# Two feature chunks of a later batch in each pass of the key loop, in place of one

**Trace summary.** The page is one execution under the profiler, slowest core; times in us unless marked ns, Lnnn a source line. Parts: engine busy times, 40 slices in busy tenths (PEclk is TensorE's granted clock), DMA queues, the critical chain, the costliest instruction groups (busy, mean ns, idle before and its releaser), DMA issues.

```text
span 1215.5 us, 20227 instructions
## 1 busy us (share of the span) xinstructions
PE 1079.1 (89%) x5929; PEld 861.3 (71%) x5930; DVE 685.8 (56%) x1433; ACT 571.3 (47%) x915; POOL 111.9 (9%) x222
## 2 busy tenths in 40 slices
PE   6978898899857318999999999999999999999995
PEld 5755465565422117888889998889999999888894
DVE  6776164465272434557566445777445544576864
ACT  2227989878859413343342333444333233344541
POOL 0000001022041330001001000101000100010101
PEclk9999999999988659999999999999999999999998
DMA  9830000111022333325325222535222422253330
GB/s 304 301 135 1 0 35 1 70 70 70 0 88 86 131 123 124 102 71 186 103 69 184 69 69 69 199 111 173 83 87 69 164 69 69 77 192 133 130 122 23
DMA packets 79513, 126.51 MB, mean 104 GB/s; under 512 B 7766, under 2 KB 40662, under 8 KB 79474
## 3 DMA queue, kind: packets, MB, share of 16 engines
q1 hardware_dynamic: 68433, 99.92, 24.9%
q0 software_dynamic: 8336, 26.01, 5.8%
q10 hardware_dynamic: 2704, 0.10, 0.2%
HBM read 91.62 MB, written 37.90 MB: 107 GB/s over the span
## 4 chain that ended last, share of the span: by engine, by line
PE 57%; issue 3%; DVE 2%; DMA 1%; ACT 0%; POOL 0%; DVEq 0%; SPq 0%; ACTq 0%; POOLq 0%
PE PS L1325 29%; PE PS L1374 26%; PE PS L1313 1%; DMA xin<-dispatched 1%; DVE hh L1015 1%; DVE xl L1035 0%; ACT relu_out L625 0%; POOL out_dram L478 0%; DVE y_out L1058 0%; DVE y_out L1045 0%; DMA dispatched<-x_all,slot_idx 0%; DVE w2l L1006 0%; PE PS L1340 0%; POOL dispatched L467 0%; DVE hx L1029 0%
## 5 line engine op out<-in xcount | busy, mean ns | idle before, releaser
L625 ACT ACTIVATE relu_out<-PS,b1T 128x512 f32<-128x512 f32 (+1 forms) x256 | 137.4, 580 | 433.9 <-PE PS L1325 366.6
L561 ACT ACTIVATE h_ring<-featT,txtT 128x512 f32<-128x512 f32 x400 | 246.5, 708 | 37.4 <-PE PS L1251 26.3
L1325 PE MATMUL PS<-xh,w1h 128*128 (+2 forms) x704 | 234.9, 334 | 10.4 <-DVE xl L1035 5.2
L1325 PE MATMUL PS<-xh,w1l 128*128 (+2 forms) x704 | 234.1, 333 | 0.0
L1325 PE MATMUL PS<-xl,w1h 128*128 (+2 forms) x704 | 233.7, 332 | 0.0
L1015 DVE CAST hh<-relu_out 128x512 fp32r<-128x512 f32 x192 | 82.2, 428 | 252.2 <-ACT relu_out L625 252.2
L1374 PE MATMUL PS<-w2h,hh 128*128 128x512 f32 x506 | 203.1, 401 | 0.0
L1374 PE MATMUL PS<-w2l,hh 128*128 128x512 f32 x506 | 197.9, 391 | 0.0
L1374 PE MATMUL PS<-w2h,hl 128*128 128x512 f32 x506 | 197.6, 391 | 0.0
L1325 PEld LDWEIGHTS PS<-xh,w1h 128*128 128x128 f32 x704 | 133.5, 190 | 21.3 <-issue 14.0
L1325 PEld LDWEIGHTS PS<-xl,w1h 128*128 128x128 f32 x704 | 133.6, 190 | 6.7
(11 more groups left out here) (190 smaller groups left out, 1142.1 us busy)
## 6 DMA issues: line engine op xcount, KB each, us to landing
w1s<-in_L_ffn_w_dram SPq DMA_DIRECT2D x64, 512.0 KB, 4.4
w2s<-in_L_ffn_w_dram SPq DMA_DIRECT2D x64, 512.0 KB, 3.6
dispatched<-blank POOLq DMA_DIRECT2D x1, 10320.0 KB, 33.6
xin<-dispatched SPq DMA_DIRECT2D x7, 1290.0 KB, 7.8
x_all<-in_x_dram SPq DMA_DIRECT2D x8, 1024.0 KB, 15.9
out_dram<-x_all SPq DMA_DIRECT2D x8, 1024.0 KB, 4.8
b2wide<-in_L_ffn_b_dram SPq DMA_DIRECT2D x8, 256.0 KB, 8.2
xin<-dispatched SPq DMA_DIRECT2D x5, 258.0 KB, 5.0
```

The costliest lines, as they stand in the source:

```text
L561: ins = act.activation(h_ring[:, t, c, :], featT[bb % 2][:, c, :], ACT.Tanh, bias=txtT[:, c, bb, ds(g * G + t, 1)])
L625: ins = act.activation(relu_out[:, f, cols], src, ACT.Relu, bias=b1T[:, ds(j * QF + f, 1)])
L1325: ins = pe.matmul(dst, wt[k][:, c, f * P:(f + 1) * P], xt[:, ds(e % 2, 1), c, a:z].rearrange("p k n -> p (k n)"), start=(c == 0 and m == 0 ...
```

**Old kernel.**

- time, median of three (lowest, highest): 1220.44 us (1220.01, 1220.45)
- the profiled execution's own time; its span: 1217.24 us; 1215.5 us
- TensorE busy over the span: 1079.1 us (89%)
- VectorE, ScalarE, GpSimd busy: 685.8, 571.3, 111.9 us
- tanh of the key loop (L561), 400 tiles: 246.5 us busy
- score products (L1251), 800: 102.9 us busy
- granted TensorE clock, mean: 0.96

**Reference program.**

```python
feat_proj = einsum('bfd,de->bfe', layernorm(x), W)
h   = tanh(txt_proj[:, None, :, :] + feat_proj[:, :, None, :] + b)
rho = einsum('bftd,d->bft', h, w[:, 0]) + (1.0 - mask)[:, None, :] * -1e30
att = softmax(rho)
txt_h = einsum('bft,btd->bfd', att, textual_features)
x = x + tanh(txt_h @ Wcw.T + bcw) * layernorm(x) + tanh(txt_h @ Wcb.T + bcb)
...
logits = layernorm(x) @ gate_w.T + gate_b        # top 1 of 8 experts
x = x + top_prob * (relu(buf @ w1 + b1) @ w2 + b2)   # rows grouped by expert, with a capacity
```

**Modification.** The number of chunks made in the loop becomes a constant, `INLOOP = 2`: each pass makes chunks 0 and 1, and chunks 2 and 3 are made behind the loop. Semaphore counts stay as they are.

```diff
+    INLOOP = 2
...
                     if bb + 2 < B:
                         pe.wait_ge(s_tfree, (bb + 3) * DC)
-                        project_chunk(0)
+                        for c2 in range(INLOOP):
+                            project_chunk(c2)
                     tokens_first(kk, g)
...
                 if bb + 2 < B:
-                    for c2 in range(1, DC):
+                    for c2 in range(INLOOP, DC):
                         ins = project_chunk(c2)
                     ins.then_inc(s_ffull, DC)
                     logit_products(bb + 2)
```

**Effect.** Change in run time: +2.3%.

The kernel with two chunks in each pass takes 1247.52 us (median of four runs, 1246.86 to 1248.93); the kernel before takes 1220.22 us in the same comparison. The ratio is 1.0226, with a 95% interval of 1.0203 to 1.0248: 27.3 us slower.

What follows compares the result with a forecast made beforehand. TensorE was to bound every pass and VectorE's chain the turn behind the loop; losses of 5.2 + 5.2 + 4.8 + 4.5 + 5.6 = 25.3 us on 1220.4 gave 1245 us, range 1237 to 1250.

Steps and rivals of the forecast that it cites:

- The passes go from ScalarE to TensorE: Key loop: with one chunk more, TensorE's pass of about 10.2 us just exceeds ScalarE's 9.86, so all passes are TensorE's.
- The size of a pass: Key loop: TensorE's 7.56 us first pass plus a 2.72 us chunk becomes about 10.2 us; five batches lose 25.3 us.
- The four passes before: Loop of the batch in rows 1 and 2: four passes take about 35.6 us, becoming 40.8, so +5.2 us.
- The chunk saved behind the loop gives nothing, as VectorE's chain is the gate: Behind the loop: the 2.72 us chunk taken away gives nothing back, as the logits product waits for VectorE's logit copy.
- The first batch breaks even: First batch: with one pass and no such VectorE chain yet, it alone breaks even.
- What follows is moved as a whole, and TensorE's early end only means waiting: Behind the loop: TensorE's earlier products would only wait for VectorE; what follows the 25.3 us loss shifts as a whole.

**Why the kernel became slower, and what the prediction had right and wrong.**

The main cause: in each pass of the key loop TensorE redoes a 2.72 us chunk that it needs only once per batch, the loop has no room for it, and the chunk saved behind the loop shortens nothing from batch 1 on. With that chunk put back behind the loop, so that only the extra work in the passes was left, the five batches with two or more chunk-making passes took 248.7 us against 226.2 us before: 22.5 us more, at a granted clock of 1.00 in all five. The whole kernel took 1244.35 us with that chunk put back, 24.0 us more than before, of which 2.7 us are the chunk put back in the first batch; the changed kernel took 27.3 us more than before.

- *The passes go from ScalarE to TensorE.* Right. Tanh takes 9.86 us per pass, TensorE's own work with one chunk about 7.3 to 7.6 us, with two chunks 10.01 us. TensorE's waits for tanh between 90 and 350 us fell from 23.3 us to 0.8 us. The loss is largest where TensorE had been behind already: the first pass of a batch loses the whole chunk, the second 1.2 to 1.5 us, a steady one only the 0.2 us by which 10.01 exceeds the 9.8 us of before (2.5 us of room, 9.8 less 7.3, filled with 2.72 us of work).
- *The size of a pass.* Mis-sized: the prediction took about 10.2 us and from it 25.3 us over five batches. It had added a chunk of 2.72 us to a first pass of 7.56 us (the sum is 10.28), and that first pass held a wait of 0.16 us for VectorE; the first pass of the batch ahead, which had no such wait, took 7.29 us. A pass with two chunks measured 10.01 us, a first one 10.0 to 10.25 us at full clock, and the five batches lost 22.5 us by the passes alone. The four passes before, given as 35.6 us, are 35.8 us up to the VectorE row that the prediction names.
- *The chunk saved behind the loop gives nothing, as VectorE's chain is the gate.* Right. From the start of VectorE's chain to the next batch's scores it took 13.47 us before and 13.47 us after. With the chunk removed behind the loop and no chunk added to the passes, the kernel took 1223.8 us, no faster than the 1220.3 us of before, and from the first scores to the experts' stage it took 356.2 us against 349.3. With 1.9 us of row products moved out of VectorE's chain, the changed kernel fell from 1247.5 to 1235.8 us, while the kernel before gained only 2.2 us by the same move, as VectorE then waited 1.4 us for TensorE there.
- *The first batch breaks even.* Right: 21.03 us against 21.06, and 23.76 with the chunk put back.
- *What follows is moved as a whole, and TensorE's early end only means waiting.* This step failed. The longer waits behind the loop, 2.4 to 2.5 us at four turns and 4.73 us (1.97 us before) at the fifth, cost clock as well. In the changed kernel the granted clock was 0.63 and then 0.69 in the ten microseconds after one stall of 2.53 us, where the same work had 1.00 before; the upper level, 1.00, is 2.4 GHz and the lower, 0.50, is 1.2 GHz. Scores that take 3.62 us took 5.23 us. Against the kernel with the chunk put back, which has no such waits at the four turns and one of 2.00 us at the fifth, the five batches took 4.3 us more. The prediction had no term for this. The batch behind them took 1.4 us more than in the kernel before, with scores of 5.00 us in place of 3.62; but with the chunk put back, and the wait ahead of it as short as before, it took 1.7 us more, so this part is not shown to come from the longer wait.

The two misses nearly cancel, so that 25.3 us forecast lie close to 27.3 us measured is in part luck. In the traces 22.5 us are the passes, 4.3 us the clock in the five batches, and 1.4 us the batch behind them. Their sum is 0.9 us more than the 27.3 us of the medians; single executions of the kernel before lay between 1217 and 1225 us, so the parts are known no better than that.

The Trainium skill, page "TensorE: Matmul & The Clock Gate", section "Loop structure matters more than you think", says that the loop nest decides whether products run at the full clock, and shows as the bad case a long wait for a DMA in front of every product, behind which the clock drops to half. The trace agrees in kind, for waits for VectorE: the clock fell behind waits of 2.53, 2.37 and 4.73 us. It also shows that the length of the wait alone does not decide, as the last section tells.

**What to carry to other kernels.**

Work repeated in every pass of a loop, to fill an engine's waits, is free only up to the gap between the loop's two engines (here 9.8 - 7.3 = 2.5 us in a steady pass), and in the passes in which the filled engine is already late there is no gap. Before work is moved off one engine behind a loop, look whether another engine's chain ends later there: if it does, the saving becomes a stall, and a stalled TensorE can lose its clock as well. A saving that yields nothing is tested by cutting the other engine's chain by a known amount, in both kernels. No run here tried a loop without the chunk that the kernel before repeats already.

**What the runs showed of the hardware that was not expected.**

Taking work away made the attention stage slower: with a chunk removed behind the loop and nothing added, the five batches took 233.9 us against 226.2 us, and their mean granted clock was 0.92 to 0.97 in place of 1.00.

Stalls of nearly the same length did not have the same effect. In the changed kernel, TensorE stood 2.53, 2.36, 2.39 and 2.37 us at four turns; products slowed behind the first and the fourth (the transposes, which take 2.0 to 2.4 us otherwise, took 3.08 and 3.55 us), and not behind the two between them (2.36 us each). With one chunk in the passes and two behind the loop, stalls of 2.53, 2.33, 2.39 and 2.37 us were followed by slow transposes at all four turns (3.48, 3.07, 3.27 and 3.28 us). The rows of the second and the fourth turn of the changed kernel show it:

```profile
226.83 2.36 PE L1121 MATMUL PS<-ident,xn 128*128 128x128 f32 x16 [2.36 <-DVE featT L804]
...
304.54 3.55 PE L1121 MATMUL PS<-ident,xn 128*128 128x128 f32 x16 [2.37 <-DVE featT L804]
```

Shorter waits were not always safe. Behind the last batch with chunks TensorE waits for VectorE's copy of the logit rows (the profile puts it down to "issue"; in the kernel before the copy ends at 342.59 + 0.68 = 343.27 us). The kernel before waited 1.97 us there, and the next scores ran at full speed:

```profile
343.37 1.03 PE L1142 MATMUL PS<-fold_e,logit_rows 128*128 128x8 f32 x8 [1.97 <-issue]
344.33 3.62 PE L1251 MATMUL PS<-h_ring,wsel 128*4 128x512 f32 x32
```

With two chunks in the passes and three behind the loop the wait there was 2.00 us, and the next scores took 5.31 us:

```profile
369.72 1.03 PE L1143 MATMUL PS<-fold_e,logit_rows 128*128 128x8 f32 x8 [2.00 <-issue]
370.68 5.31 PE L1252 MATMUL PS<-h_ring,wsel 128*4 128x512 f32 x32
```

Inside the loop none of the kernel before's 22 waits for tanh, of up to 1.4 us, was followed by slow scores; in two of the other kernels one wait of 1.41 us was (1.89 us in place of 1.04). What decides between them was not isolated.
